# One of four score products per block of a chunked scan on GpSimd, from a copy of the scores in SBUF

**Trace summary.** The page is one execution under the profiler, slowest core; times in us unless marked ns, Lnnn a source line. Parts: engine busy times, 40 slices in busy tenths (PEclk is TensorE's granted clock), DMA queues, the critical chain, the costliest instruction groups (busy, mean ns, idle before and its releaser), DMA issues. The chain is left out here.

```text
span 531.4 us, 7345 instructions; the slowest of 8 cores (511.5 to 531.4 us)
## 1 busy us (share of the span) xinstructions
PE 416.4 (78%) x2630; PEld 232.2 (44%) x2630; DVE 367.7 (69%) x602; ACT 277.1 (52%) x470; POOL 184.5 (35%) x182
## 2 busy tenths in 40 slices
PE   0199996189797776799237697999994899999985
PEld 0033442144364553343212343445781455666664
DVE  4796699966779997472734754188867966578725
ACT  3856963427175796954358973153712344535421
POOL 2763003534716698200000000056626733334300
PEclk9999998579877878688557888788897699999999
DMA  8980002002294225900092000835665000000001
GB/s 222 327 257 7 1 11 34 0 0 61 53 316 134 58 62 198 282 37 0 17 339 120 0 1 1 218 121 139 203 192 159 1 2 0 1 2 2 0 1 39
DMA packets 15415, 48.05 MB, mean 90 GB/s; under 512 B 4564, under 2 KB 6996, under 8 KB 13204
## 3 DMA queue, kind: packets, MB, share of 16 engines
q1 hardware_dynamic: 14516, 41.30, 26.7%
q10 hardware_dynamic: 864, 6.29, 3.7%
HBM read 40.57 MB, written 3.87 MB: 84 GB/s over the span
## 5 line engine op out<-in xcount | busy, mean ns | idle before, releaser
L559 PE MATMUL m_bank<-cin,big 128*128 128x512 f32 (+1 forms) x112 | 52.0, 614 | 18.1 <-DVE cin L215 18.1
L2045 ACT ACTIVATE work<-a_bank,a_nmax 128x128 f32<-128x128 f32 (+3 forms) x64 | 33.2, 524 | 54.6 <-DVE a_nmax L2154 54.5
L2090 POOL TENSOR_SCALAR work<-work,a_total 128x128 f32<-128x128 f32 (+3 forms) x64 | 35.8, 573 | 53.8 <-DVE a_total L2160 53.8
L2154 DVE TENSOR_REDUCE a_nmax<-a_bank 128x1 f32<-128x128 f32 (+3 forms) x64 | 28.3, 485 | 23.8 <-PE a_bank L1896 23.7
L559 PEld LDWEIGHTS m_bank<-cin,big 128*128 128x128 f32 (+1 forms) x112 | 20.6, 191 | 47.6 <-issue 44.8
L1894 PE MATMUL a_bank<-a_keys,a_q 64*128 64x128 f32 (+3 forms) x128 | 29.2, 535 | 7.7 <-ACT work L2045 5.8
L906 ACT ACTIVATE m_late<-m_bank 128x512 f32<-128x512 f32 x32 | 19.0, 597 | 28.2 <-PE m_bank L662 28.0
L1940 PE MATMUL a_bank<-a_q,big 128*128 128x256 f32 x128 | 33.2, 386 | 0.0
L1867 PE MATMUL a_bank<-big,wq 128*128 128x256 f32 x128 | 31.6, 414 | 0.8 <-ACT a_values L2015 0.8
L1867 PEld LDWEIGHTS a_bank<-big,wq 128*128 128x128 f32 x128 | 26.7, 209 | 6.1 <-ACT a_values L2015 1.3
L1450 PE MATMUL f_bank<-big,f_xq 128*128 128x512 bf16 x64 | 20.4, 483 | 9.1 <-ACT f_h L1532 6.5
(11 more groups left out here) (326 smaller groups left out, 1027.6 us busy)
## 6 DMA issues: line engine op xcount, KB each, us to landing
big<-in_w1T SPq DMA_DIRECT2D x2, 2048.0 KB, 14.1
work<-in_w2T SPq DMA_DIRECT2D x2, 2048.0 KB, 13.6
wq<-in_wq SPq DMA_DIRECT2D x1, 4096.0 KB, 21.7
big<-in_wo ACTq DMA_DIRECT2D x1, 4096.0 KB, 17.8
big<-in_winT SPq DMA_DIRECT2D x1, 2048.0 KB, 20.4
m_wout<-in_woutT SPq DMA_DIRECT2D x1, 2048.0 KB, 12.9
big<-in_winT SPq DMA_DIRECT2D x1, 2016.0 KB, 17.8
work<-in_fT SPq DMA_DIRECT2D x6, 256.0 KB, 5.3
```

Of the source, the lines that this page charges most:

```text
L559: mm = nc.tensor.matmul(out[0:width, :], win[:, i, first:first + width], cin[:, i, :], start=(i == 0), stop=(i == CT - 1))
L2045: nc.scalar.activation(probs[:, n % NP_, 0:w], scores_bank(n)[:, 0:w], ACT.Exp, bias=nmax[:, n % NT:n % NT + 1], accum_out=total[:, n % NT ...
L2090: nc.gpsimd.tensor_scalar(probs[:, n % NP_, 0:w], probs[:, n % NP_, 0:w], total[:, n % NT:n % NT + 1], 1.0, ALU.mult, ALU.mult).then_inc(p ...
L2154: nc.vector.tensor_reduce(nmax[:, n % NT:n % NT + 1], scores_bank(n)[:, 0:w], AX.X, ALU.max, negate=True).then_inc(dv_max, 1)
```

**Old kernel.**

| what | value |
|---|---|
| time, median of 3 runs (lowest to highest) | 533.43 us (532.35 to 533.5) |
| the profiled execution's own time, its span | 533.17 us, 531.4 us |
| busy share of the span: PE, VectorE, ScalarE, GpSimd | 78%, 69%, 52%, 35% |
| products with the scores (L1209): count, first and last start | 32, 142.6 and 206.6 us |
| diagonal sums (L1199), starts in blocks 0, 1, 6, 7 | 153.2, 160.8, 201.6, 209.4 us |
| load of the second feed-forward weights (w2T): issue, median to landing | 211.7 us, 13.6 us |

**Reference program.**

```python
def _ssd_chunk_scan(x, dt, A, B, C, D, chunk):
    ...
    dAc = jnp.cumsum(dA, axis=2)
    seg = dAc[:, :, :, None, :] - dAc[:, :, None, :, :]
    mask = jnp.tril(jnp.ones((chunk, chunk), bool))
    Lmat = jnp.where(mask[None, None, :, :, None], jnp.exp(seg), 0.0)
    xdt = xr * dtr[..., None]
    y_diag = jnp.einsum('bclhn,bcshn,bclsh,bcshp->bclhp', Ch, Bh, Lmat, xdt)
    ...
    y_off = jnp.einsum('bclhn,bclh,bchpn->bclhp', Ch, jnp.exp(dAc), prev)
    y = (y_diag + y_off).reshape(b, s, h, p)
    return y + x * D[None, None, :, None]
```

**Patch.** In each block the product of step 1 (`POOL_STEP`) is done by GpSimd, in place in the same room; the other three stay on VectorE. GpSimd reads the scores from a copy in SBUF, in `acc[:, 0]`, which VectorE makes once before the loop. GpSimd's product for step 1 of block m stands in its program behind its work of step 0 of that block: the finishing of block m - 1 (L996, L999), the addition of squares from block 5 on, and in blocks 2, 4 and 6 an addition of the third conditioning stage. PE waits for a semaphore of its own (`pool_m`) at step 1, and at the other steps for VectorE's counter with three counts per block.

```diff
--- before.py
+++ after.py
@@ -405,6 +405,10 @@
         held = c.enter_context(nc.psum_tensor("m_held", [P, 512], F32))
         cbs = held[:, 0:TT * CHUNK].rearrange("p (t l) -> p t l", t=TT)
         k.scan_decay = held[:, TT * CHUNK:TT * CHUNK + 4 * CT]
+
+        cbs_pool = acc[:, 0, 0:TT * CHUNK].rearrange("p (t l) -> p t l", t=TT)
+        POOL_STEP = 1
+        by_vector = lambda n: n + 1 - (n + TT - POOL_STEP) // TT
         scratch = a["scratch"]
 
 
@@ -424,6 +428,7 @@
         dv_parts = sem("dv_parts")
         pool_st, pool_y, pool_yt, act_xd = sem("pool_st"), sem("pool_y"), sem("pool_yt"), sem("act_xd")
         pool_init, pool_wout, pool_sq = sem("pool_init"), sem("pool_wout"), sem("pool_sq")
+        pool_m = sem("pool_m")
         act_scaled, w1_rest, w2_rest = sem("act_scaled"), sem("w1_rest"), sem("w2_rest")
         scr = sem("scr")
 
@@ -730,7 +735,10 @@
                     if t == 3 and m + 1 < HT:
                         block_states(m + 1)
 
-                    pe.wait_ge(dv_m, n + 1)
+                    if t == POOL_STEP:
+                        pe.wait_ge(pool_m, m + 1)
+                    else:
+                        pe.wait_ge(dv_m, by_vector(n))
                     apart(pe, k)
                     for par in range(2):
                         for hp in range(4):
@@ -1006,7 +1014,12 @@
                     pool.wait_ge(pool_sq, m - 1)
                 nc.gpsimd.tensor_tensor(xc[:, 0, :], xc[:, 0, :], xc[:, m, :], ALU.add).then_inc(pool_sq, 1)
 
+            pool.wait_ge(dv_init, 6)
             for n in range(HT * TT):
+                if n % TT == POOL_STEP:
+                    pool.wait_ge(act_exp, n + 1)
+                    nc.gpsimd.tensor_tensor(lmat[:, n % ROOMS, :, :], lmat[:, n % ROOMS, :, :],
+                                            cbs_pool[:, n % TT, :].unsqueeze(1).broadcast_to([P, HPT, CHUNK]), ALU.mult).then_inc(pool_m, 1)
                 if n % TT == 0 and n:
                     finish(n // TT - 1)
                     if n // TT >= 5:
@@ -1145,6 +1158,7 @@
             v.wait_ge(pe_tables, 4)
             nc.vector.tensor_copy(cd[:, :, :].rearrange("p n h -> p (n h)"), bank[1][:, :]).then_inc(dv_tables, 1)
             v.wait_ge(dv_tables, 4)
+            nc.vector.tensor_copy(acc[:, 0, 0:TT * CHUNK], held[:, 0:TT * CHUNK]).then_inc(dv_init, 1)
 
             v.wait_ge(second.weighed, 2 * CT)
             v.wait_ge(k.kept, 2 * 16)
@@ -1205,9 +1219,10 @@
             for m in range(HT):
                 for t in range(TT):
                     n = m * TT + t
-                    v.wait_ge(act_exp, n + 1)
-                    nc.vector.tensor_tensor(lmat[:, n % ROOMS, :, :], lmat[:, n % ROOMS, :, :], cbs[:, t, :].unsqueeze(1).broadcast_to([P, HPT, CHUNK]),
-                                            ALU.mult).then_inc(dv_m, 1)
+                    if t != POOL_STEP:
+                        v.wait_ge(act_exp, n + 1)
+                        nc.vector.tensor_tensor(lmat[:, n % ROOMS, :, :], lmat[:, n % ROOMS, :, :], cbs[:, t, :].unsqueeze(1).broadcast_to([P, HPT, CHUNK]),
+                                                ALU.mult).then_inc(dv_m, 1)
                     if t == 0 and m >= 1:
 
                         block_sum(m - 1)
```

**After the run.** Slower: a run takes 4.8% more time than it did.

The changed kernel takes 558.85 us (557.68 to 559.84) against 533.46 us (532.35 to 534.42): a ratio of 1.0484, 95% interval 1.0454 to 1.0514. It is slower by 25.4 us.

What follows compares the result with a forecast made beforehand. The prediction took a closed loop through GpSimd and PE as the bound: blocks 1 to 6 66 us against 48.4, +17; block 7 +1; lower clock some +3; about +20 us, so 552.5 us, between 546 and 559.

Steps and rivals of the forecast that it cites:

- the closed chain: Loop: GpSimd's product waits behind the finishing, PE's step 1 for the product, the next sums for PE; 9.9 us per block.
- The product's place costs, and its price hardly: GpSimd's program: the product's price, 1.27 us, is small; its place behind the finishing of the block before is not.
- A block of 9.9 us at the full clock: Per block: sums to finishing's end 3.5 us, product and handover 1.4, PE's part 4.4, step 3 0.5, handover 0.1.
- Half of the blocks at the lower clock: Loop: PE's part about 2 us longer at its lower clock, in half of the blocks; some +3 us.
- The additions ahead of the product: GpSimd: third conditioning additions in blocks 2, 4 and 6, squares from block 5; 1.27 us each, 6.3 us up to block 6.
- Block 7, put at +1 us: Last block of the loop: it has no states to form, so it adds only 1 us.
- The delay passes on behind the loop: Behind the loop: second feed-forward weights load only after the last sums, so the delay continues, less perhaps 1 or 2 us.
- The freed VectorE gives nothing: Loop: VectorE, freed of 5.4 us in eight blocks, then waits, so nothing is gained.
- the way to 528 us: Loop, rival: GpSimd's product early enough that VectorE stays the bound, its 5.4 us come off; chance of faster 0.03.

**Why the prediction was wrong in its size.**

Main cause: GpSimd's product for step 1 stands in its program behind the finishing of the block before, which waits for that block's diagonal sums; PE waits at step 1 for the product, and the next sums wait for PE. So the blocks run one behind the other in one closed chain, and the loop, from the first sums to the last, takes 87 us instead of 56 (median over the cores). With the product one place earlier, ahead of the finishing, and nothing else changed, the kernel took 1.0101 times the time before, against 1.0484 with the change. A block is counted from the sums of the block before to its own sums. The closed chain makes PE wait, and with these waits PE runs at its lower clock level for most of the loop; this makes the loss larger, by about 10 of the 31.6 us that the loop grew: with spare PE products in the waits it took 76.8 us.

- **The direction and the closed chain: right.** The prediction was 552.5 us with a range of 546 to 559, slower with 0.95. Measured were 558.85 us; the ratio of 1.0484 put on the first time of before, 533.43 us, is 559.2, just past the range. The forecast growth was 19 us, the measured one 25.4.
- **The product's place costs, and its price hardly: right as to the cause, but the price counts too.** With all products on VectorE and only an instruction of 0.1 us in GpSimd's place, the kernel still took 1.0267 times the time before, so the place alone makes about half of the loss in the kernel's time, and 21.0 of the 31.6 us in the loop. The rest goes with the product, 1.27 to 1.72 us in each block of the chain.
- **A block of 9.9 us at the full clock: too long by 0.6, from a row misread.** Where PE ran at its full level for a whole block, with eight spare PE products put into its wait, the block took 9.28 us. The prediction took PE's part, from step 1 to the end of step 3, as 4.9 us, counted from a row at 171.27 us. Four rows of diagonal products stand between the sums at 170.17 and at 177.79 us of the kernel before, so that row is step 0, and the three behind it are steps 1 to 3:

```profile
171.97 0.45 PE L738 MATMUL m_diag<-m_late,m_xeo 64*32 64x64 f32 x32
...
173.37 0.46 PE L738 MATMUL m_diag<-m_late,m_xeo 64*32 64x64 f32 x32 [0.18 <-DVE m_late L1209]
...
176.10 0.78 PE L738 MATMUL m_diag<-m_late,m_xeo 64*32 64x64 f32 x32 [0.44 <-DVE m_late L1209]
```

From step 1 that is 4.2 us instead of 4.9, and the sum 9.2 instead of 9.9. PE's part took 3.8 us without VectorE's waits, and product and handover 1.8 us instead of 1.4, as the product took 1.71 us where 1.27 had been put. These two nearly cancel.
- **Half of the blocks at the lower clock, each about 2 us longer, some +3 us: the step that failed.** On the slowest core PE ran at the lower level behind its wait in all of blocks 1 to 6: the products of a step took 0.68 us instead of 0.46 and the states 3.08 instead of 1.67. PE's part was 6.7 us instead of 3.8, so 2.9 longer and not about 2, and a block without additions ahead of the product took 12.14 us. Six times 2.9 is 17 us where the prediction had 3; three blocks at its own 2 us would already be 6. Six times 12.14 is 72.8 us, where the prediction had six times 9.9, which is 59.4, and 3. Together 10.4 us are missing; the overlong 9.9 hid some of it.
- **Why nearly all blocks and not half.** The mix of half and half is that of the kernel before, in which PE's waits in the loop were 1.1 us at most for VectorE; the change gives PE waits of 2.7 to 4.7 us in six blocks, and 24.0 us in all with block 7. That these waits hold the clock down was shown by filling them: with eight spare products of 128x128 ahead of the waits of blocks 1 to 6 the granted clock in the middle of the loop went from 0.53 to 0.68 over the cores to 0.79 to 0.97, the loop from 87.3 to 76.8 us and the ratio from 1.0484 to 1.028. The Trainium skill, "TensorE: Matmul & The Clock Gate", section "What's actually happening", says that the default state is throttled and activity releases the throttle; the trace agrees, with more work on PE and a higher clock. The waits are not the only way down: with the product ahead of the finishing, one block of core 6 ran at 0.50 although PE was busy for 8.91 of its 9.33 us and did not wait for GpSimd. What brought the clock down there stays open.
- **The additions ahead of the product, put at 1.27 us each, 6.3 us in blocks 2, 4, 5 and 6: 4.9 us.** Blocks 1 to 6 took 77.7 us, and 77.7 - 72.8 = 4.9. Blocks 2 and 4 were only 0.8 us longer than block 3: behind the addition the product took 1.27 us, and not the 1.72 of block 3.
- **Block 7, put at +1 us: +2.2.** It took 10.0 us instead of 7.8; on the other cores it took 11.3 to 12.5.
- **The sum.** Predicted for the start of the last sums was 17 + 3 + 1 = 21 us later; it was 29.8: 29.3 from blocks 1 to 6 (77.7 - 48.4), 2.2 from block 7, less 1.8 because block 0 ended earlier on this core.
- **The delay passes on behind the loop, less perhaps 1 or 2 us: nearly right.** Of 29.8 us at the last sums, 28.0 were left where VectorE sums the second feed-forward weights and 26.6 at the end of the span.
- **The freed VectorE gives nothing: right here, and no gain showed with the order mended.** VectorE was busy for 54.3 of 58 us in the middle of the loop before and for 34.8 after. With the product ahead of the finishing, the loop still took 58.6 us in the median over the cores, against 55.7 before, so the way to 528 us that stood against the forecast was not met by that run either.

**What to carry to other kernels.**

Work moved to an idle engine takes its place in that engine's program: look at what stands ahead of it there and what that waits for. If whatever uses the moved work leads round to that same thing, the blocks run one behind the other, and the full latency of every member counts, however small each price is. Put the moved work ahead of the waiting item if its own inputs are there earlier. When a change gives PE a wait of some us in every turn of a loop, as the 2.7 to 4.7 us here, price PE's later work at its lower clock, not at the mix that the old trace shows.

**What the runs showed of the hardware.**

Where passes of VectorE and GpSimd over SBUF overlapped, the later one took longer, by nearly as much as they overlapped. In the changed kernel's block 3, GpSimd's finishing product (L1007), a pass of the third conditioning stage (L199) and GpSimd's product with the scores (L1021):

```profile
178.73 1.27 POOL L1007 TENSOR_TENSOR m_y<-m_y,m_yt 128x512 f32<-128x512 f32 x1
...
179.20 1.35 DVE L199 TENSOR_TENSOR work<-work 128x512 f32<-128x512 f32 x1
...
179.95 1.72 POOL L1021 TENSOR_TENSOR m_late<-m_late,m_acc 128x512 f32<-128x512 f32 x1
```

L199, with both inputs in SBUF, overlapped L1007 by 0.80 us and took 1.35 us, where its shortest in this trace is 0.66. L1021 overlapped L199 by 0.60 us and took 1.72 us, where its shortest is 1.26. Either is about as long as if it had begun its work when the one before it ended: 0.55 us of L199 lie behind the end of L1007, and 1.12 us of L1021 behind the end of L199. This reading fits the two rows; no run isolates it. It bears on the size of a term only, 0.45 us in blocks 1 and 3 of the chain. The Trainium skill, "SBUF — State Buffer", section "SBUF: two separate sides", says that the port pair shared by the two engines is an exclusive lock, also against a VectorE pass with two SBUF inputs when GpSimd's reads SBUF; the rows come near to that, 0.1 us short of the times alone.

The 48 products whose results are not used, put into PE's waits, made the changed kernel 2.0% faster: on a closed chain, work that keeps PE's clock up in a wait was worth more than it cost.
